# Degree histogram of a graph layer: one-hots stored as pairs of edge columns and compared with bf16 digit pairs in SBUF

### Which function is being tuned?

```python
# x: 6250 x 256, src and dst: 100000 edges
xn = layernorm(x)
mask = (src != dst)                                   # self loops are not counted
deg = segment_sum(concat(mask, ones(n)), concat(dst, arange(n)))
dinv = rsqrt(deg)
w = dinv[fsrc] * dinv[fdst] * concat(mask, ones(n))
gnn = segment_sum(w[:, None] * (xn @ W)[fdst], fsrc)
x = x + gnn + linear_attention(xn)                    # 8 heads
x = x + mixture_of_experts(layernorm(x))              # 8 experts, top 2
```

### Which lines change?

Both one-hots are laid out as (pair of edge columns, digit, column within the pair), so that the innermost dimension of output and both inputs is two neighbouring bf16 elements. The digits to compare with, so far f32 in PSUM (`B[7]`), are stored as bf16 in SBUF, each twice. The comparisons have as many elements as before. TensorE takes column `b` as every second element of its pair. `group_cmp`, a small scratch of another step, moves to the free end of `ACC` to make room.

```diff
--- before.py
+++ after.py
@@ -173,6 +173,10 @@
         ident, iota, tri, ones = (CONST[:, k * P:(k + 1) * P] for k in range(4))
         acc = grid(ACC, 0, NT + 1, D)
 
+        def edge_pairs(area, at, edges, digits):
+
+            return piece(area, at, edges * digits, BF16).rearrange("p (b d two) -> p b d two", d=digits, two=2)
+
         def small(k, n=NT, dt=F32):
             return piece(SMALL, 50 * k, n, dt)
 
@@ -190,8 +194,8 @@
         q_all = grid(W1A, 0, KD, NT * P)
         xr = grid(W2A, 0, NT, D)
 
-        oh_lo = [grid(W1A, S1 + s * 1416, HB, P, BF16) for s in range(2)]
-        oh_hi = [grid(W1A, S1 + s * 1416 + HB * P // 2, HB, NT, BF16) for s in range(2)]
+        oh_lo = [edge_pairs(W1A, S1 + s * 1416, HB, P) for s in range(2)]
+        oh_hi = [edge_pairs(W1A, S1 + s * 1416 + HB * P // 2, HB, NT) for s in range(2)]
         bias3 = W1A[0:3, S1 + 2832:S1 + 2832 + 3 * D // 2].bitcast(BF16)
         ones_b = W1A[0:3, S1 + 3216:S1 + 3216 + P // 2].bitcast(BF16)
         bias_in3 = ACC[0:3, 0:3 * D]
@@ -206,7 +210,8 @@
 
         srcI, dstI, packed = (piece(W2A, S2 + k * EC, EC, I32) for k in range(3))
         group_of, lo_of, hi_of = (piece(W2A, S2 + 3 * EC + k * EC // 2, EC, BF16) for k in range(3))
-        group_cmp = grid(W2A, S2 + 2 * KEYS, CG, NGR - 1)
+        group_cmp = grid(ACC, NT * D, CG, NGR - 1)
+        digit_pairs = piece(W2A, S2 + 2 * KEYS, 2 * P, BF16)
         row_no, row_place = (piece(ACC, NT * D + NROWS * k, NROWS) for k in range(2))
         row_step = [piece(BIG, 5350 + NROWS * k, NROWS) for k in range(2)]
         sign_scratch = [piece(BIG, 3100 + 400 * s, EC, BF16) for s in range(2)]
@@ -635,11 +640,14 @@
             def onehots(t, s):
 
                 when(dve, tk_v, oh_free, t - 1)
-                lo = lo_of[:, bass.ds(t * HB, HB)].unsqueeze(2)
-                hi = hi_of[:, bass.ds(t * HB, HB)].unsqueeze(2)
-                digits = B[7][:, 0:P].unsqueeze(1)
-                tt(oh_lo[s], lo.to_broadcast([P, HB, P]), digits.to_broadcast([P, HB, P]), ALU.is_equal)
-                tt(oh_hi[s], hi.to_broadcast([P, HB, NT]), digits[:, :, 0:NT].to_broadcast([P, HB, NT]), ALU.is_equal).then_inc(oh_ready, 1)
+                def edges(a, n):
+                    return a[:, bass.ds(t * HB, HB)].rearrange("p (b two) -> p b two", two=2).unsqueeze(2).to_broadcast([P, HB // 2, n, 2])
+
+                def digits(n):
+                    return digit_pairs[:, 0:2 * n].rearrange("p (d two) -> p d two", two=2).unsqueeze(1).to_broadcast([P, HB // 2, n, 2])
+
+                tt(oh_lo[s], edges(lo_of, P), digits(P), ALU.is_equal)
+                tt(oh_hi[s], edges(hi_of, NT), digits(NT), ALU.is_equal).then_inc(oh_ready, 1)
 
 
 
@@ -757,7 +765,7 @@
                     dve.drain()
                 return 1 - at
 
-            ch.link(dve.tensor_copy(B[7][:, 0:P], iota))
+            ch.link(dve.tensor_copy(digit_pairs.rearrange("p (d two) -> p d two", two=2), iota.unsqueeze(2).to_broadcast([P, P, 2])))
             at = sort_within(range(1, 5), 0)
             dve.wait_ge(prefix_ready, 1)
             nb = slice(0, NBK)
@@ -1423,7 +1431,7 @@
 
                 when(pe, tk_t, oh_ready, t + 1)
                 for b in range(HB):
-                    last = mm(B[5][:, 0:NT], oh_lo[s][:, b, :], oh_hi[s][:, b, :], start=False, stop=False)
+                    last = mm(B[5][:, 0:NT], oh_lo[s][:, b // 2, :, b % 2], oh_hi[s][:, b // 2, :, b % 2], start=False, stop=False)
                 last.then_inc(oh_free, 1)
 
             def unpacked_columns(k, f):
```

### What does the profiler show before the change?

How to read it: one execution, slowest core, us unless ns; L and a number is a source line. 1 busy time by engine, 2 the same in 40 slices (tenths; PEclk the granted TensorE clock), 3 DMA queues, 4 the chain that set the end, 5 groups by cost and what they waited for, 6 DMA issues and landing times.

```text
span 2376.8 us, 50764 instructions
## 1 busy us (share of the span) xinstructions
PE 2121.1 (89%) x11974; PEld 1685.4 (71%) x11975; DVE 1228.3 (52%) x2165; ACT 1154.7 (49%) x2830; POOL 1366.4 (57%) x1380
## 2 busy tenths in 40 slices
PE   2999887889988888888989996689999999999997
PEld 1666555766666666666666674348999999999997
DVE  8998996555655655565655667442222222222221
ACT  3564335666666666666666665822322233222332
POOL 3424774777777777777777773014444544444443
PEclk9999888999999999999999999859999999999999
DMA  4000005333333333333333342647666666666663
GB/s 153 1 9 20 5 4 160 104 106 104 105 105 105 106 104 106 104 106 104 106 104 103 104 123 83 223 152 210 181 186 181 177 180 181 187 180 177 179 181 76
DMA packets 135355, 290.30 MB, mean 122 GB/s; under 512 B 28452, under 2 KB 76768, under 8 KB 135171
## 3 DMA queue, kind: packets, MB, share of 16 engines
q0 software_dynamic: 68736, 140.65, 23.6%
q1 hardware_dynamic: 66563, 149.00, 19.2%
HBM read 253.61 MB, written 34.37 MB: 121 GB/s over the span
## 4 chain that ended last, share of the span: by engine, by line
PE 54%; DVEq 12%; DVE 11%; issue 11%; POOL 9%; DMA 2%; ACT 0%; POOLq 0%; SPq 0%; ACTq 0%
PE B L1502 16%; PE B L1606 16%; PE B L1615 15%; POOL edge_rows L503 5%; DVE ACC L562 5%; POOL BIG L516 4%; DVEq L899 4%; DVEq L891 2%; DVEq L731 2%; PE B L1475 2%; PE B L1575 2%; DVE W2A L562 1%; DVE BIG L562 1%; DVEq L898 1%; PE B L1594 1%
## 5 line engine op out<-in xcount | busy, mean ns | idle before, releaser
L516 POOL DMA_INDIRECT BIG<-table,W2A x848 | 801.7, 945 | 279.1 <-issue 226.6
L562 DVE TENSOR_TENSOR ACC<-ACC,B 128x512 f32 x848 | 582.9, 687 | 397.2 <-PE B L1502 290.9
L1171 ACT ACTIVATE BIG<-B,SMALL 128x128 f32<-128x128 f32 (+1 forms) x889 | 250.4, 387 | 531.4 <-PE B L1606 531.4
L1502 PE MATMUL B<-BIG,W2A 128*128 128x256 f32 x1696 | 418.2, 390 | 74.9 <-DVE ACC L562 60.0
L1502 PE MATMUL B<-BIG 128*128 128x256 f32 x1696 | 415.7, 389 | 36.9 <-DVE ACC L562 19.2
L1502 PEld LDWEIGHTS B<-BIG,W2A 128*128 128x128 f32 x1696 | 290.6, 189 | 178.8 <-issue 153.1
L1502 PEld LDWEIGHTS B<-BIG 128*128 128x128 f32 x1696 | 298.6, 190 | 145.8 <-issue 105.1
L1606 PEld LDWEIGHTS B<-BIG,W1A 128*128 128x128 f32 x3360 | 393.4, 193 | 10.1 <-DVE BIG L565 2.6
L1606 PE MATMUL B<-BIG,W1A 128*128 128x128 f32 x3360 | 394.3, 276 | 3.8 <-DVE BIG L565 3.8
L1615 PE MATMUL B<-W2A,BIG 128*128 x1680 | 381.9, 381 | 1.8 <-issue 1.1
L536 POOL DMA_INDIRECT out_dram<-BIG,SMALL x105 | 170.5, 1623 | 342.4 <-DVE BIG L565 324.7
(11 more groups left out here) (250 smaller groups left out, 1949.5 us busy)
## 6 DMA issues: line engine op xcount, KB each, us to landing
W1A<-in_w SPq DMA_DIRECT2D x105, 1024.0 KB
BIG<-table,W2A POOLq DMA_INDIRECT x848
W2A<-in_w SPq DMA_DIRECT2D x1, 8192.0 KB, 27.7
token_x<-BIG SPq DMA_DIRECT2D x24, 256.0 KB, 2.1
out_dram<-ACC SPq DMA_DIRECT2D x1, 6144.0 KB
W2A<-in_x SPq DMA_DIRECT2D x1, 3584.0 KB, 13.4
table<-ACC SPq DMA_DIRECT2D x2, 1792.0 KB, 9.9
W2A<-in_x SPq DMA_DIRECT2D x1, 2560.0 KB
```

The source lines that it names most:

```text
L516: pool.indirect_dma_start(G[h][:, u, :], None, table, bass.IndirectOffsetOnAxis(ap=dst_T[:, c:c + 1], axis=0)).then_inc(gath[h][u // 2], 16)
L562: return dve.tensor_tensor(o, a, b, op)
L1171: return nc.scalar.activation(o, i, fn, **kw)
L1502: last = mm(B[u][:, k * D:(k + 1) * D], OH[h % 2][:, u, k * P:(k + 1) * P], G[h][:, u, :], start=True, stop=True)
```

### How fast was the old version?

| | us |
|---|---|
| median of 3 runs | 2377.87 (2377.55 to 2380.19) |
| profiled execution, its span | 2376.8 |
| histogram products on TensorE (L1426), first and last start | 184.5, 360.7 |
| scatters of edge rows (L503), first and last start | 204.5, 367.6 |
| from the first key product of a tile to that of the next, no histogram between | 5.19 (371.20 to 376.39) |
| first gather of the main stage (L516), start | 393.58 |

### What happened to the run time?

| | before | after |
|---|---|---|
| median, us | 2379.03 (4 runs) | 2400.23 (4 runs) |
| span of the profiled execution, us | 2376.8 | 2398.7 |
| last histogram product, start, us | 360.7 | 313.6 |
| last scatter of edge rows, start, us | 367.6 | 400.2 |
| first gather of the main stage, start, us | 393.6 | 415.9 |

A forecast was written before the change was run, and what follows sets the result against it. The prediction took GpSimd's 128 scatters and the read-back, not the histogram, to bound the gathers' start. Scatter waits of 29 us plus 7 for table scaling, less 9, gave +27 us: 2404 us, range 2376 to 2430.

The forecast's parts named there:

- VectorE limits the histogram stage before, and the comparisons fall to 1.25 and 0.48 us: One-hot comparisons on VectorE: 2.28 plus 0.96 us a pair set the pace; bf16 side by side makes it 1.7 us.
- TensorE then needs about 7 us a tile instead of VectorE's 9.7, and the histogram ends 33 us earlier, near 328 us: Histogram stage: TensorE becomes the limit, 5.2 us of its own tile plus three histograms of 0.58 us.
- this is not what the gathers wait for: Path to the gathers: 128 GpSimd scatters, one every 1.26 us up to 368 us, then a 9 us read-back.
- scatters that keep their pace: Strongest other side, at GpSimd's edge-row scatters: no slowdown, only the 9 us won, 2369 us; faster had chance 0.17.
- a scatter waits out the comparison in progress, 0.39 us on average, 29 us in all: Scatters beside two-SBUF-operand comparisons: period 1.65 instead of 1.26 us, 75 scatters instead of 98 from 204.5 to 328 us.
- the table scaling, now amid the scatters, costs about 7 us more: Table scaling, now falling amid GpSimd's scatters: about 7 us added to the loss.
- 9 us come back, as the table stores are out of the way of the read-back: Read-back after the scatters: with table stores out of its way, gathers start some 9 us earlier at best.

### Why was the prediction right, and which of its terms was mis-sized?

The main cause of the 21 us is that each comparison of the one-hots reads both its inputs from SBUF since the digits left PSUM, and that GpSimd's 128 scatters of the sorted edge rows, which are on the path to the main stage's gathers, have to wait while such a VectorE operation runs. The number that shows it: with the same fast paired comparisons and only the digits put back into PSUM, the kernel took 2377.1 us instead of 2400.2.

- **Forecast: VectorE limits the histogram stage before, and the comparisons fall to 1.25 and 0.48 us**, read off another bf16 operation of the same kernel that runs at 0.61 ns an element. Right for the long one, 1.22 us (before 2.28). The short one takes 0.56 us (before 0.96), 0.71 ns an element; that cost nothing, as VectorE now waits for TensorE. bf16 without the pairs does not give the rate: with bf16 digits but unpaired one-hots the long comparison took 2.28 us. The Trainium skill, "VectorE: DVE Perf Modes", What auto-detection actually checks, says that the 16-bit double rate wants every tensor 16-bit with step 1 or -1; the unpaired form has an input with step 0, and the trace agrees. TensorE reads the interleaved one-hots at no cost: a histogram product's median is 187 ns after and 185 before.
- **Forecast: TensorE then needs about 7 us a tile instead of VectorE's 9.7, and the histogram ends 33 us earlier, near 328 us.** This term was mis-sized, and the sum did not follow from its own rates: 46 pairs of comparisons are 15.3 tiles, and 2.7 us on each gives 41 us and an end near 320. The rest is the tile, which takes 6.6 us: three histograms add 1.4 us to its 5.2 and not 1.7, because the row of a histogram lasts 0.58 to 0.60 us but the next product starts 0.44 us after it began:

```profile
293.47 0.60 PE L1434 MATMUL B<-W1A 128*128 128x49 bf16 x16
293.91 1.11 PE L1400 MATMUL B<-BIG 128*128 128x256 f32 x4
```

Over 15 tiles that is 5 us. The histogram ends at 314 us, 47 us before its old time.

- **Forecast: this is not what the gathers wait for.** Right, and the reason why a stage 47 us shorter is worth 10 us at most. The chain runs through the 128 scatters, one every 1.26 us, the read-back and the unpacking. With one operand in PSUM for every long VectorE operation beside the scatters (comparisons and table scaling), the kernel took 2369.3 us, 0.46% less than before: that is what the shorter stage is worth, and it is the 2369 us which the forecast gave for scatters that keep their pace.
- **Forecast: a scatter waits out the comparison in progress, 0.39 us on average, 29 us in all.** The mechanism held, the size came out smaller: 24.5 us over 68 scatters and not 29 over 75. With the histogram over at 314 us fewer scatters were exposed, which follows from the mis-sized end of the histogram, and the first nine waited only 0.25 us each, as the comparisons had not yet reached their full pace. In the steady part the wait was 0.38 us, close to the forecast's figure, but partly by luck: it was worked out for scatters that start at random moments, and in the trace four scatters a tile ran in step with TensorE's tiles, with waits of 1.01, 0.35, 0 and 0.19 us. Read off one single scatter in the trace of before, the mechanism stood on a thin basis; the variants bear it out. With digits from SBUF every form of the comparison stretches scatters: to 2.0 us with the paired bf16 ones, to 2.78 us as a rule with the unpaired ones in bf16 (2455.4 us for the kernel) and as much with f32 digits in the old form (2455.2 us). With digits from PSUM neither the old f32 form nor the paired bf16 form does (at most 1.08 us).
- **Forecast: the table scaling, now amid the scatters, costs about 7 us more.** (VectorE scales the node table by the result of the histogram.) Right, though the forecast showed no working for it. The four scatters beside it took 8.6 us more than usual, where before one had lost 1.8. With the digits left in SBUF and only the scale factors read from PSUM the kernel took 2392.5 us instead of 2400.2.
- **Forecast: 9 us come back, as the table stores are out of the way of the read-back.** The size was right, the place only in part: the read-back went from 9.05 to 4.80 us, which is 4.25; the last scatter's landing and the way to the first gather gave another 6.0 us, of which 1.8 is the old stretched scatter that the term above has already: 8.4 us in all.

The sum by measured terms is 24.45 + 6.8 - 8.45 = 22.8 us, less 0.5 us by which the scatters began earlier: 22.3 us at the first gather, and 21.9 us in the span. The forecast was 27 us, and the missing 4 to 5 us are the scatters' wait beside the comparisons, too large in the forecast because it had the histogram end too late.

The Trainium skill, "SBUF — State Buffer", Practical consequences, states that a VectorE instruction with two SBUF inputs contends with a GpSimd instruction that reads SBUF, and that one with a single SBUF input outside the two-port modes does not. The runs agree on both: a scatter took up to 3.50 us beside two inputs, and at most 1.08 us in the run where every long operation had one of its inputs in PSUM. What the scatter reads at its start is not shown by a trace; that it is its row indices is argued, not measured.

### What carries over to other kernels?

Before an operand moves from PSUM to SBUF, look at what GpSimd does at that time: if it issues indirect DMAs that something waits for, price each one with the rest of the VectorE operation in progress (here about 1 us at most beside comparisons of 1.22 us, 2.5 us beside operations of 3.9 us). A small constant operand can stay in PSUM: the bf16 digits kept the fast rate there (1219 ns), the f32 scale factors their old one (12.6 us), so the layout and the place are two choices, to be tried apart. And ask of each stage that becomes faster which later work slides to a new neighbour: the scaling, harmless at the end of the scatters, cost 8.6 us in their middle.

### What did the runs show of the hardware?

- A GpSimd indirect DMA of 0.96 us that is issued beside a VectorE operation with two SBUF operands ends about 0.83 us after that operation (first scaling operation over at 322.66 us, scatter at 323.48). It passes between two operations that follow each other without a gap, so it waits for one of them and not for the row: beside scaling operations of 3.9 us each scatter took 3.50 us. A VectorE operation that starts while the scatter runs does not lengthen it (0.96 us at 293.98 us, comparison from 294.33 us).
- VectorE does not pay for it: comparisons took 1223 ns with scatters waiting for them and 1219 ns without, the old form 2283 and 2280 ns.
- A bf16 comparison with one operand in PSUM ran at the rate of one with both in SBUF (1219 against 1223 ns for 2048 elements). In both, operands and output had their innermost pair side by side; without the pairs, from SBUF, it took 2284 ns.
